# A transformer block: embedding and first normalisation in tiles of 128 and 117 rows instead of pairs of images

### Which function is being tuned?

```python
patches = ...                                   # 64 images, 49 patches of 768 numbers each
h = einsum('bnk,kd->bnd', patches, W) + b       # embedding, 256 wide
h = h + attention(layernorm(h))                 # 16 heads of 16, rotary, causal, per image
h = h + experts(layernorm(h))                   # 8 experts, each takes 6 of the 49 tokens
```

### What does the change do?

Rows are cut into 13 blocks of 245 (five images), each a tile of 128 and one of 117 rows, padded to 128 columns: 26 tiles. A tile's sum goes to one of three buffers `h_tile`; its rows are then moved inside SBUF to the pair layout `h_all` by DMA. Seven tiles are embedded in the fill, the others by a table; tiles 7 and 9 use the bank of the projection. Transposed rows are spread over images in two or three pieces per tile. The low parts in the fill alternate between DVE and POOL. Some matmuls that only keep TensorE busy are added at the start, after the last steps and ahead of the routing; masks become an array of their own.

```diff
+BLOCK = 5 * T
+TILES = 2 * ((ROWS + BLOCK - 1) // BLOCK)
+FILL_TILES = 7
+EMBEDDED = {0: (7, 8), 1: (9, 10), 4: (11,), 5: (12,), 6: (13,), 8: (14,), 9: (15,), 10: (16,), 11: (17,), 12: (18,),
+            13: (19,), 14: (20,), 16: (21,), 17: (22,), 18: (23,), 20: (24,), 21: (25,)}
+TURNED = {1: (7, 8), 3: (9,), 4: (10,), 5: (11,), 7: (12,), 8: (13,), 9: (14,), 10: (15,), 11: (16,), 12: (17,),
+          13: (18,), 15: (19,), 16: (20,), 17: (21,), 19: (22,), 20: (23,), 21: (24,), 23: (25,)}
...
-        EARLY, READY = 5, 7
+        EARLY, READY = 4, 6
...
+        h_tile = [sb(f"h_tile{j}", D) for j in range(3)]
...
+        def wait_rows(eng, e):
+
+            if e >= 0:
+                eng.wait_ge(s_h[e % 3], 16 * sum(len(pair_pieces(k)) for k in range(e % 3, e + 1, 3)))
...
                     wait_low(sp, u - 2)
                     sp.dma_start(raw_patches(u), io["patchesT"][u]).then_inc(s_pat[u % 2], 16)
+
+            def rows_by_pair(e):
+
+                wait_rows(sp, e - 3)
+                wait(sp, dve_h, e + 1)
+                for pair, row, at, n in pair_pieces(e):
+                    sp.dma_start(h_all[row:row + n, pair * D:(pair + 1) * D], h_tile[e % 3][at:at + n, :]
+                                 ).then_inc(s_h[e % 3], 16)
...
-            for u in range(READY, PAIRS):
-                load_patches(u)
+            for e in range(TILES):
+                if e + READY < TILES:
+                    load_patches(e + READY)
+                rows_by_pair(e)
...
-                wait(pe, dve_h, upto(t + AHEAD))
+                wait(pe, dve_h, embedded_by(t - 1))
...
+            pe.wait_ge(s_clear, 1)
+            for _ in range(6):
+                nc.tensor.matmul(p_t0[:], v_blocks[:, 0:P], v_blocks[:, 0:512], start=True, stop=True)
             embed(0)
...
             def embedded(u):
                 wait(dve, pe_h, u + 1)
-                nc.vector.tensor_tensor(rows_of(u), p_s[0:TOK, embed_bank(u):embed_bank(u) + D], b_tok[0:TOK, :],
-                                        ALU.add).then_inc(dve_h, 1)
+                wait(dve, pool_xn, u - 2)
+                wait_rows(dve, u - 3)
+                nc.vector.tensor_tensor(h_tile[u % 3][:], embed_bank(u), b_tok[:], ALU.add).then_inc(dve_h, 1)
...
-                if exists(t + AHEAD + 1, PAIRS):
-                    patches_low(t + AHEAD + 1)
+                for u in EMBEDDED.get(t, ()):
+                    if CAST <= u + 1 < TILES:
+                        patches_low(u + 1)
...
             ident = consts[:, C_ID:C_ID + P]
+            keep_clock_up(nc, consts, banks[0][0], 12)
             pe.wait_ge(r_gate, 1)
```

More of the change, by code:

```diff
@@ L48 @@
 C_HEAD = C_SIN + 2 * T
[L49 to L52, removed]
+C_ROT = C_HEAD + SH
 C_MASKF = C_ROT + P
@@ L89, in exists, with embedded_by, turned_by, tile_rows @@
     return not isinstance(u, int) or 0 <= u < n
+def embedded_by(t):
+    return FILL_TILES if t < 0 else min(TILES, FILL_TILES + sum(len(e) for s, e in EMBEDDED.items() if s <= t))
+def turned_by(t):
+    return min(TILES, FILL_TILES + sum(len(e) for s, e in TURNED.items() if s <= t))
 def upto(n):
     return max(0, min(n, PAIRS))
+def tile_rows(tile):
+    lo = tile // 2 * BLOCK + tile % 2 * P
+    return lo, min(lo + P, (tile // 2 + 1) * BLOCK, ROWS)
+def pair_pieces(tile):
+    lo, end = tile_rows(tile)
+    at, out = lo, []
+    while at < end:
+        n = min(end, (at // TOK + 1) * TOK) - at
+        out.append((at // TOK, at % TOK, at - lo, n))
+        at += n
+    return out
+def image_pieces(tile):
+    lo, end = tile_rows(tile)
+    at, out = lo, []
+    while at < end:
+        img, n = at // T, min(end, (at // T + 1) * T) - at
+        if out and n == T and out[-1][4] == T and img % GI:
+            out[-1][3] += 1
+        else:
+            out.append([img // GI, img % GI * TP + at % T, at - lo, 1, n])
+        at += n
+    return out
+def image_count(tiles):
+    return sum(len(image_pieces(e)) for e in range(tiles))
+def last_tile(row):
+    return next(e for e in range(TILES) if tile_rows(e)[0] <= row < tile_rows(e)[1])
 def build_attention(nc, io, h_all, xn2_all, logits, consts):
@@ L120, in build_attention @@
         mask_cols = sb("mask_cols", SC, BF16)
-        patches = [sb(f"patches{j}", KC * TOK) for j in range(2)]
-        patch_parts = [parts(f"patch{j}", KC * TOK) for j in range(2)]
+        patches = [sb(f"patches{j}", KC * P) for j in range(2)]
+        patch_parts = [parts(f"patch{j}", KC * P) for j in range(2)]
+        h_tile = [sb(f"h_tile{j}", D) for j in range(3)]
         xn = [sb(f"xn{j}", D) for j in range(2)]
-        xnT_parts = [parts(f"xnT{j}", DC * XT) for j in range(2)]
+        xnT_parts = [parts(f"xnT{j}", XT + GI * TP) for j in range(2)]
         turn_cos = sb("turn_cos", 2 * GT)
@@ L141, in build_attention @@
         probsT = sb("probsT", HPAIRS * TOK)
-        inverse = sb("inverse", DC * TOK)
+        masks = probsT[:, 0:P + SC + TOK]
+        b_proj = scores[:, 0:D]
+        b_high = scores[:, D:2 * D].bitcast(F32R)
+        row_wide = sb("row_wide", D)
+        inverse = row_wide[:, 0:DC * TOK]
         attnT = sb("attnT", DC * TOK)
@@ L147, in build_attention @@
         row_inv = sb("row_inv", HEADS)
[L148 to L157, removed]
+        small = sb("small", 25)
+        stats, stats2 = small[:, 0:6], small[:, 6:12]
+        moments = [small[:, 12 + 2 * j:14 + 2 * j] for j in range(2)]
+        moments2 = small[:, 16:18]
+        var_eps = [small[:, 18 + j:19 + j] for j in range(2)]
+        var_eps2 = small[:, 20:21]
+        rstd = [small[:, 21 + j:22 + j] for j in range(2)]
+        rstd2 = small[:, 23:24]
+        minus_half = small[:, 24:25]
         p_s = ctx.enter_context(nc.psum_tensor("p_s", [P, STRIPS * 512], F32))
@@ L167, in build_attention @@
         s_wtok = [sem(f"s_wtok{k}") for k in range(W_CUTS)]
-        s_const2 = sem("s_const2")
+        s_const, s_const2, s_btok, s_wqkv, s_rest = (
+            sem(n) for n in ("s_const", "s_const2", "s_btok", "s_wqkv", "s_rest"))
         s_first = [sem(f"s_first{u}") for u in range(READY)]
-        dve_plo, dve_kb, act_kb = sem("dve_plo"), sem("dve_kb"), sem("act_kb")
-        s_const, s_btok, s_wqkv, s_rest = (sem(n) for n in ("s_const", "s_btok", "s_wqkv", "s_rest"))
         s_pat = [sem(f"s_pat{j}") for j in range(2)]
+        s_h = [sem(f"s_h{j}") for j in range(3)]
         s_half, s_pads, s_clear, s_mask, s_ones, s_bhigh, s_brows = (
@@ L177, in build_attention @@
                              "pe_x2T", "pe_lg"))
-        act_wtok, act_wqkv, act_phi, act_xT, act_v, act_exp, act_pT, act_inv, act_x2T, act_lg = (
+        act_wtok, act_wqkv, act_phi, act_xT, act_v, act_exp, act_pT, act_inv, act_x2T, act_lg, act_kb = (
             sem(n) for n in ("act_wtok", "act_wqkv", "act_phi", "act_xT", "act_v", "act_exp", "act_pT", "act_inv",
[L180 to L183, removed]
+                             "act_x2T", "act_lg", "act_kb"))
+        dve_wtok, dve_wqkv, dve_plo, dve_h, dve_st, dve_mom, dve_eps, dve_xlo, dve_cos, dve_sin, dve_kb = (
+            sem(n) for n in ("dve_wtok", "dve_wqkv", "dve_plo", "dve_h", "dve_st", "dve_mom", "dve_eps", "dve_xlo",
+                             "dve_cos", "dve_sin", "dve_kb"))
         dve_max, dve_sub, dve_sum, dve_rec, dve_attn, dve_res, dve_st2, dve_mom2, dve_eps2 = (
@@ L194, in build_attention @@
         LAST = PAIRS + 5
-        AHEAD = 9
-        FILL = AHEAD + 1
+        CAST = FILL_TILES + 2
+        BORROWED = (FILL_TILES, FILL_TILES + 2)
         def wait_low(eng, u):
-            wait(eng, *((dve_plo, u + 1) if u < FILL else (pool_plo, u + 1 - FILL)))
+            if u >= CAST:
+                wait(eng, pool_plo, CAST // 2 + u + 1 - CAST)
+            elif u % 2:
+                wait(eng, pool_plo, (u + 1) // 2)
+            else:
+                wait(eng, dve_plo, u // 2 + 1)
+        def wait_rows(eng, e):
+            if e >= 0:
+                eng.wait_ge(s_h[e % 3], 16 * sum(len(pair_pieces(k)) for k in range(e % 3, e + 1, 3)))
         def embed_bank(u):
-            return (2 + u % 2 if u < AHEAD else 2) * 512
+            if u in BORROWED:
+                return p_mix[:, 0:D]
+            col = (2 + u % 2 if u < FILL_TILES else 2) * 512
+            return p_s[:, col:col + D]
         block = ctx.enter_context(nc.Block())
@@ L271, in transpose_probs @@
                 wait(pe, act_inv, t)
-                wait(pe, act_xT, upto(t + AHEAD))
-                wait(pe, dve_xlo, upto(t + AHEAD))
+                wait(pe, act_xT, image_count(turned_by(t)))
+                wait(pe, dve_xlo, image_count(turned_by(t)))
                 wait(pe, act_pT, 2 * t)
@@ L285, in project @@
                 wait(pe, dve_res, t)
+                wait(pe, dve_h, BORROWED[-1] + 1)
                 for c in range(DC):
@@ L295, in queries_keys @@
                     pe.wait_ge(dve_wqkv, 1)
-                    wait(pe, dve_xlo, GP * (g + 1))
```

(186 more changed lines are left out.)

43 lines of the change are left out of this document (16 added, 27 removed).

### What does the profiler show before the change?

How to read it: one execution, slowest core, us unless ns; L and a number is a source line. 1 busy time by engine, 2 the same in 40 slices (tenths; PEclk the granted TensorE clock), 3 DMA queues, 4 the chain that set the end, 5 groups by cost and what they waited for, 6 DMA issues and landing times. The chain is left out here.

```text
span 456.5 us, 12426 instructions
## 1 busy us (share of the span) xinstructions
PE 405.6 (89%) x4750; PEld 355.5 (78%) x4750; DVE 312.4 (68%) x684; ACT 214.2 (47%) x559; POOL 265.4 (58%) x245
## 2 busy tenths in 40 slices
PE   4896689999999999999999979886799889997896
PEld 4786568888888888888888867665788879896684
DVE  3785477686686776777777776683676587986154
ACT  3334345545645644644644535542123346554363
POOL 7775169789789789779878557334060544431000
PEclk9998899999999999999999999999699989999899
DMA  8431011021111111112100000000200303100044
GB/s 235 178 108 28 27 28 29 29 55 28 30 46 37 29 33 51 29 29 54 30 1 2 1 3 3 1 4 1 92 1 1 108 20 95 46 13 1 0 142 141
DMA packets 10952, 20.42 MB, mean 45 GB/s; under 512 B 1152, under 2 KB 5632, under 8 KB 10896
## 3 DMA queue, kind: packets, MB, share of 16 engines
q1 hardware_dynamic: 10896, 19.64, 14.7%
HBM read 16.43 MB, written 3.21 MB: 43 GB/s over the span
## 5 line engine op out<-in xcount | busy, mean ns | idle before, releaser
L523 ACT COPY probsT<-p_pT 128x392 f32<-128x392 f32 x64 | 28.0, 488 | 70.0 <-PE p_pT L279 70.0
L646 DVE TENSOR_REDUCE row_max<-p_s 128x16 f32<-128x784 f32 x32 | 31.2, 975 | 24.8 <-PE p_s L261 24.8
L701 POOL TENSOR_TENSOR patch_lo<-patches,patch_hi 128x588 fp32r<-128x588 f32 x22 | 32.2, 1464 | 26.8 <-ACT patch_hi L459 26.8
L738 POOL TENSOR_SCALAR xn<-h_all,moments,rstd 98x256 f32<-98x256 f32 x32 | 39.7, 1240 | 3.3
L771 POOL TENSOR_SCALAR xn_all<-h_all,moments,rstd 98x256 f32<-98x256 f32 x32 | 39.3, 1227 | 3.3
L475 ACT COPY v_blocks<-p_s 49x128 f32<-49x128 f32 x128 | 33.3, 260 | 8.1 <-PE p_s L316 5.3
L338 PE MATMUL p_s<-w_tok_hi,patch_hi 128*98 128x256 f32 x192 | 30.6, 295 | 6.5 <-ACT w_tok_hi L489 6.3
L530 ACT ACTIVATE probs<-scores 128x392 f32<-128x392 f32 x64 | 30.9, 531 | 10.6 <-DVE scores L651 10.6
L279 PE MATMUL p_pT<-consts,probs 128*128 128x128 f32 x256 | 35.0, 280 | 0.0
L279 PEld LDWEIGHTS p_pT<-consts,probs 128*128 128x128 f32 x256 | 27.4, 141 | 9.3 <-issue 9.2
L768 POOL TENSOR_TENSOR rstd<-var_eps,minus_half 98x1 f32<-98x1 f32 x32 | 18.1, 565 | 28.5 <-DVE var_eps L677 28.4
(11 more groups left out here) (158 smaller groups left out, 1125.8 us busy)
## 6 DMA issues: line engine op xcount, KB each, us to landing
patches<-in_patchesT SPq DMA_DIRECT2D x27, 294.0 KB, 2.8
out_rows<-final SPq DMA_DIRECT2D x8, 392.0 KB
w_e<-in_L_ffn_Wqkv SPq DMA_DIRECT2D x8, 384.0 KB, 3.4
k_blocks<-in_patchesT SPq DMA_DIRECT2D x5, 294.0 KB, 7.8
wo_e<-in_L_ffn_Wo SPq DMA_DIRECT2D x8, 128.0 KB, 2.5
k_blocks<-in_L_tok_W SPq DMA_DIRECT2D x2, 384.0 KB, 4.1
k_blocks<-in_L_attn_w_qkv SPq DMA_DIRECT2D x1, 768.0 KB, 9.3
consts<-in_consts SPq DMA_DIRECT2D x1, 344.0 KB, 8.1
```

Source lines behind the costliest of these rows:

```text
L646: nc.vector.tensor_reduce(row_max[:], view(p_s, 0, P, 0, [[512, STRIPS], [T, SH], [1, T]]), AX, ALU.max).then_inc(dve_max, 1)
L701: nc.gpsimd.tensor_tensor(patch_parts[u % 2][1][:], raw_patches(u), patch_parts[u % 2][0][:].bitcast(F32), ALU.subtract).then_inc(pool_plo, 1)
L738: nc.gpsimd.tensor_scalar(xn[u % 2][0:TOK, :], h_all[0:TOK, u * D:(u + 1) * D], moments[0:TOK, 0:1], rstd[0:TOK, 0:1], ALU.subtract, ALU.m ...
```

### How fast was the old version?

| what | value |
|---|---|
| time, median of 3 | 458.79 us (454.22 to 464.75) |
| profiled execution | 458.39 us, span 456.5 us |
| PE busy | 405.6 us (89%) |
| DVE busy | 312.4 us (68%) |
| POOL busy | 265.4 us (58%) |
| ACT busy | 214.2 us (47%) |
| PE busy between 150 and 200 us | 48.92 of 50 us |

### What happened to the run time?

Run time went up by 22.9%.

The changed kernel takes 561.99 us (median; 559.41 to 565.41) against 458.09 us for the kernel before in the same comparison: ratio 1.2291, 95% interval 1.2245 to 1.2337. The ratio is that of the means, without one slow execution of the kernel before (464.75 us). It is slower by 104 us; 488 us had been predicted, with 506 as the upper end.

The account below looks back on a forecast made before the run. TensorE was taken as back to back in the rebuilt part, with a loop through a transfer added. 458.8 + 29 + 6 + 9 - 8.6 - 2 = 492, given as 488 us for overlapping waits; range 458 to 506.

Parts of the forecast that it names:

- The ring: Loop through a transfer: the sum of tile u waits until tile u-3 is moved, behind a load; 29 us in twelve steps.
- The step that failed: Loop steps: low part 0.65 us later, rows landing 3.3 us after issue; sum 2.0 or 3.2 us later per step.
- 29 us predicted for twelve waits: Loop steps: sum and next scores come 2.0 us later in eight steps and 3.2 us in four.
- 9 and 6 us predicted: Fill: round trips of tiles 3 to 6, 13 us less two embeddings, 9; steps 0 and 1, two tiles each, about 6.
- The saving: Loop: 26 tiles for 32 pairs, six steps without their embedding, 6 x 1.43 = 8.6 us saved.
- The estimate for the other side: Rows land within about a microsecond of the low part, no wait, saved embeddings leave about 444 us; chance of faster 0.13.
- the main sum: Whole kernel: 458.8 + 29 + 6 + 9 - 8.6 - 2 = 492 us, given as 488.

### Why the direction was right and the size wrong

**The main cause.** On the queue that issues all transfers, the move of a finished tile's rows stands behind the load of a later tile; in the loop that load waits until GpSimd has made the low part of a tile in the very step in which the next sum wants the row buffer back. The sum waits for the move, the scores for the sum, and the next low part, by way of the exponentials and the high part on ScalarE, for the scores: a ring that 18 of the 26 sums go through. Shown by issuing each move as soon as its sum is there and changing nothing else: 457.58 us instead of 561.99, the time of the kernel before (ratio 1.0011), with no wait of a sum for a move where there had been 94.7 us.

**The ring was predicted, its length was not.** The step that failed is the size of this way: the prediction took 3.3 us from the end of the low part to the landing of the rows, estimated from a load that lands in 2.8 us. Measured in three successive turns of the changed kernel, up to the start of the sum: 4.58, 4.66 and 7.44 us; over the twelve waits of steps 4 to 17 4.03 to 7.68, mean 5.4. The row moves aren't small change behind the load: the queue is busy 1.45 us issuing two pieces (0.34 for a load of 384 KB), and a piece of 79 rows holds the sum for more than 5 us after its issue (issue over at 157.25, sum at 162.78), most of it with 0.06 of the DMA engines busy, one in sixteen. With these pieces cut into 64 and 15 rows the turn was 4.03 us and the kernel 542.0 us, 20 us less. The Trainium skill says under "DMA: Bandwidth & Descriptors", section "Why a DMA increments its semaphore by 16 and not by 1", that a transfer runs on the largest number of engines up to 16 that divides its outer dimension, so 79 rows on one and 64 on sixteen. The trace agrees: a busy share of 0.06 from 158.5 to 162.5 us in the turn of 7.44 us, and with the piece cut 0.53 from 148.5 to 151.8 us in the turn of 4.03.

**A term left out: the clock.** The sum priced every matmul at full speed; a slower clock behind each wait stood in it at nothing. After an idle stretch of 3.19 us ahead of the scores TensorE came back at about half its clock: the granted clock was 0.55 from 133.09 to 136.85 us, where it had been 1.00 from 120.86 to 130, the scores took 1.58 us for 0.91 and the transposes 1.97 for 1.09. From 120 to 310 us it was 0.87 on average (first row below, the figure ahead of the last two). What follows them in the ring is delayed as well: the low part ended 141.53 - 133.09 = 8.44 us after the step's start where it was 127.72 - 120.86 = 6.86 in the step that began at full clock. Thirteen matmuls without a use in each of twelve waits, on top of the cut pieces, took the time from 542.0 to 522.5 us, with the granted clock at 1.00 from 110 to 290 us (second row):

```profile
120.00:310.00 190.00, 136.31 (x1661) 116.38 (x1654) 92.85 (x229) 68.73 (x197) 102.39 (x94) 0.87 0.12 35
110.00:290.00 180.00, 171.48 (x2269) 154.11 (x2275) 105.38 (x266) 80.10 (x239) 117.80 (x107) 1.00 0.13 39
```

So of the 104 us about 20 are the pieces of 79 rows, 20 the clock behind the twelve waits, and 65 the ring itself (522.5 - 457.6); the three hang together, as the first two cost time only through the waits of the ring. The 65 still hold what the clock costs in the fill and in steps 0 and 1, where nothing filled the waits and it stood at 0.79 and 0.76; that part was not measured.

**Steps 4 to 18: 29 us predicted for twelve waits, 70.4 measured.** The stretch took 199.2 us, and 128.8 with the moves issued early. Of the difference 11.3 us went with the pieces of 79 rows cut and 19.5 more with the clock held; 39.6 are the way through the queue. The mechanism was right, the two terms above mis-sized it.

**Fill and steps 0 and 1: 9 and 6 us predicted, 20.9 and 18.3 measured.** In the fill each of four waits was priced at one landing of 3.3 us; they lasted 4.00 to 7.80. A low part that lets a load go can itself be late: that of tile 5 comes on GpSimd behind the normalisation of tile 3, so the wait of tile 4's sum includes tile 3's whole way. And the sums of tiles 5 and 9 wait for a move with a piece of 79 rows: with it cut they waited 4.01 us for 7.44 and 7.77 for 11.93, and the fill and steps 0 and 1 took 3.0 and 4.1 us less. DVE's timeline of the changed kernel shows the sums of tiles 3 to 6, and of tile 9 in step 1:

```profile
23.41 0.42 DVE L660 TENSOR_TENSOR h_tile<-p_s,b_tok 128x256 f32<-128x256 f32 x1 [4.00 <-DMA h_all<-h_tile]
32.53 0.42 DVE L660 TENSOR_TENSOR h_tile<-p_s,b_tok 128x256 f32<-128x256 f32 x1 [7.45 <-DMA h_all<-h_tile]
42.52 0.42 DVE L660 TENSOR_TENSOR h_tile<-p_s,b_tok 128x256 f32<-128x256 f32 x1 [7.44 <-DMA h_all<-h_tile]
58.16 0.42 DVE L660 TENSOR_TENSOR h_tile<-p_s,b_tok 128x256 f32<-128x256 f32 x1 [7.80 <-DMA h_all<-h_tile]
97.52 0.42 DVE L660 TENSOR_TENSOR h_tile<-p_mix,b_tok 128x256 f32<-128x256 f32 x1 [11.93 <-DMA h_all<-h_tile]
```

With the moves issued early the sums of tiles 3 to 6 came at 21.12, 24.99, 28.11 and 34.62 us. The 6 us for steps 0 and 1 are what two tiles in a step cost without any wait (25.9 us for 19.6 with the moves issued early); the waits in them, 12.0 us more, had no term of their own.

**The saving was right where it was counted.** Six steps without an embedding were to save 8.6 us; with the waits gone, steps 2 to 30 took 8.1 us less. The estimate for the other side, 444 us if the wait vanished, was too low all the same: with the moves issued early it was 457.6. In that kernel's profile the fill gained 3.6 us, but steps 0 and 1, which now embed two tiles each, cost 6.4, which the estimate of 444 left out though the main sum had 6 for them, and the rest of the program took 3.0 us longer, which may be no effect of the change. So the larger tiles alone bring nothing that could be measured here.

### What carries over to other kernels?

On a queue that issues in order, look at what each issue waits for, and follow what stands behind it: a transfer whose data is ready can be held by a load in front of it that waits for work of the same step. Before a reused buffer is priced by its transfer time, look for a ring through it, and then count in the ring the time to issue, the landing of the slowest piece, and the slower clock after each wait.

### What did the runs show of the hardware that had not been expected?

- A move of 19 to 98 rows of 1 KB inside SBUF occupied the issuing queue longer than a load of 384 KB: 0.59 to 1.72 us each, median 0.736, against a median of 0.34.
- The row count of a transfer can weigh more than its bytes: 79 rows landed with one in sixteen DMA engines busy, and cutting them into 64 and 15 shortened the turn from 7.44 to 4.03 us although one more transfer was issued; a turn with a piece of 98 rows took 4.58.
- After an idle stretch of 3.19 us TensorE returned at about half its clock (granted clock 0.55, scores 1.58 us for 0.91); with filling matmuls up to the scores the granted clock stayed at 1.00, and that was worth 19.6 us.
